# Differential attention with a mixture-of-experts gate on 8 cores: token loads first and from two queues, another choice of experts, 25 down-projection chunks, re-laid engine orders

## The edit

The tokens lie in memory as four contiguous blocks and are loaded first on the SyncE queue, all ahead of Wq and of unit 0. The constants and Wk are issued from the ScalarE queue. The layer statistics come in two batches (5 and 4 tiles, own rows in the first) in place of three, and the low part of Wk moves from GpSimd to VectorE. 34 matmuls on zeros open TensorE's work. The experts are chosen with the instruction that gives the eight largest values and with `match_replace`. The hidden activations lie in a ring over four units, so that the down projection takes 25 chunks (24 of 128 and one of 96) in place of 27 (18 of 128, 9 of 96), with one copy of a unit's transposed chunks. The order of each engine is a written list; in it the own rows, the queries and unit 0 come behind the first token transposes, the keys of each half directly behind the tokens, and the last down projection comes ahead of the output products.

```diff
@@ -39,20 +39,22 @@
 HID = 2 * INTER
 SLOTS = 5
 LOW = {u: ("pool", "pool") for u in range(1, UNITS)}
-TILES = [P, P, HID - 2 * P]
-WARM = 12
+RING = 4
+LAST = HID - 2 * P
+WARM = 34
 LAMBDA_INIT = 0.8 - 0.6 * math.exp(-0.3 * 12)
 EPS = 1e-5
 BIG = 3.0e38
 
 
 C_ID, C_MASK, C_HM, C_DELTA, C_EARLY = 0, P, 2 * P, 2 * P + HEADS, 2 * P + HEADS + R
-C_LOWER, C_MEAN, C_LATE = 0, EXPERTS * EXPERTS, EXPERTS * EXPERTS + HEADS // 2
+C_MEAN, C_LATE = 0, HEADS // 2
...
+def chunks(u):
+
+    first = u // RING * RING * HID
+    a, b = ((v * HID - first) // P for v in (u, u + 1))
+    if u == UNITS - 1:
+        return [(a, P), (a + 1, P), (a + 2, LAST)]
+    return [(c, P) for c in range(a, b)]
+
+
+W2_AT = [sum(len(chunks(v)) for v in range(u)) * P * E for u in range(UNITS)]
...
+ORDER = {
+    "pe": listed("""
+        x_transposed 0, own, queries, keys 0, x_transposed 1, up 0 0, logits, up 0 1, keys 1, values_in 0, values_in 1, scores 0 0, scores 0 1,
+        values_in 2, hidden_t 0, up 1 0, scores 1 0, up 1 1, values_in 3, scores 1 1, transpose 0 0, scores 2 0, up 2 0, down 0, transpose 0 1,
+        up 2 1, hidden_t 1, scores 2 1, transpose 1 0, down 1, scores 3 0, transpose 1 1, up 3 0, hidden_t 2, scores 3 1, transpose 2 0, up 3 1,
+        scores 4 0, transpose 2 1, down 2, hidden_t 3, up 4 0, scores 4 1, transpose 3 0, down 3, transpose 3 1, up 4 1, scores 5 0, up 5 0,
+        scores 5 1, hidden_t 4, up 5 1, weighted_sum 0 0, down 4, up 6 0, transpose 4 0, scores 6 0, scores 6 1, hidden_t 5, up 6 1, up 7 0, down 5,
+        transpose 5 0, weighted_sum 0 1, transpose 6 0, up 7 1, hidden_t 6, weighted_sum 1 0, weighted_sum 1 1, down 6, up 8 0, hidden_t 7,
+        variance, up 8 1, down 7, hidden_t 8, spread, down 8, output 0, output 1
+    """),
+    "act": listed("""
+        wk_parts, normalise 0, own, x_transposed 0, queries, normalise 1, keys 0, x_transposed 1, wv_parts, tanh 0 0, split_up 1 0, logits, lambda,
+        split_up 1 1, keys 1, tanh 0 1, values_in 0, values_in 1, exponentials 0 0, split_up 2 0, tanh 1 0, values_in 2, hidden_t 0,
+        exponentials 0 1, split_up 2 1, tanh 1 1, exponentials 1 0, values_in 3, split_up 3 0, exponentials 1 1, transpose 0 0, transpose 0 1,
+        split_up 3 1, hidden_t 1, exponentials 2 0, tanh 2 0, transpose 1 0, tanh 2 1, exponentials 2 1, split_up 4 0, transpose 1 1, split_up 4 1,
+        hidden_t 2, exponentials 3 0, tanh 3 0, transpose 2 0, split_up 5 0, tanh 3 1, transpose 2 1, exponentials 3 1, split_up 5 1, hidden_t 3,
+        exponentials 4 0, tanh 4 0, transpose 3 0, exponentials 4 1, split_up 6 0, tanh 4 1, transpose 3 1, split_up 6 1, tanh 5 0,
+        exponentials 5 0, hidden_t 4, exponentials 5 1, split_up 7 0, tanh 5 1, tanh 6 0, split_up 7 1, transpose 4 0, hidden_t 5, exponentials 6 0,
+        exponentials 6 1, split_up 8 0, tanh 6 1, tanh 7 0, transpose 5 0, split_up 8 1, transpose 6 0, hidden_t 6, tanh 7 1, tanh 8 0, hidden_t 7,
+        tanh 8 1, hidden_t 8
+    """),
+    "dve": listed("""
+        wk_parts, normalise 0, moments 1, x_transposed 0, normalise 1, lambda_dots, queries, keys 0, x_transposed 1, hidden 0 0, lambda,
+        route_scores, keys 1, route_groups, hidden 0 1, maxima 0 0, route_experts, maxima 0 1, route_weights, maxima 1 0, combine 0, hidden 1 0,
+        maxima 1 1, hidden 1 1, maxima 2 0, combine 1, maxima 2 1, hidden 2 0, hidden 2 1, combine 2, maxima 3 0, maxima 3 1, hidden 3 0,
+        hidden 3 1, maxima 4 0, combine 3, maxima 4 1, hidden 4 0, combine 4, hidden 4 1, maxima 5 0, maxima 5 1, hidden 5 0, combine 5, hidden 5 1,
+        hidden 6 0, maxima 6 0, maxima 6 1, combine 6, hidden 6 1, hidden 7 0, hidden 7 1, l_eps, heads_out 0, heads_out 1, squares, hidden 8 0,
+        variance, hidden 8 1, factors, spread
+    """),
+    "pool": listed("""
+        split_up 1 0, split_up 1 1, set_apart 0 0, split_up 2 0, split_up 2 1, set_apart 0 1, split_up 3 0, split_up 3 1, split_up 4 0,
+        split_up 4 1, split_up 5 0, split_up 5 1, split_up 6 0, split_up 6 1, split_up 7 0, split_up 7 1, split_up 8 0, split_up 8 1
+    """),
+}
...
+                sp.dma_start(xn[:, 2 * n:2 * n + 2], xk[n]).then_inc(d_x[n], 16)
 
             tokens(0)
             tokens(1)
+            sp.dma_start(xo_raw[:, :], xo).then_inc(d_xo, 16)
+            tokens(2)
+            tokens(3)
             sp.dma_start(wraw[:, 0], wq).then_inc(d_wq, 16)
-            tokens(2)
+            sp.dma_start(gw[:, :, :], gate_t).then_inc(d_gate, 16)
+            sp.dma_start(vec[:, :], vecs).then_inc(d_vec, 16)
...
+                n = sum(rows == P for _, rows in chunks(u))
+                sp.dma_start(down_w[:, u % SLOTS, 0:n], w2[W2_AT[u]:W2_AT[u] + n * P * E].rearrange("(p n e) -> p n e", n=n, e=E)).then_inc(d_down[u], 16)
+                if u == UNITS - 1:
+                    sp.dma_start(down_w[0:LAST, u % SLOTS, 2], w2_last).then_inc(d_down[u], 16)
...
             unit_up(0)
-            tokens(3)
-            sp.dma_start(wraw[:, 1], wk).then_inc(d_wk, 16)
-            sp.dma_start(gw[:, :, :], gate_t).then_inc(d_gate, 16)
-            sp.dma_start(vec[:, :], vecs).then_inc(d_vec, 16)
+            sp.dma_start(wraw[:, 2], wv).then_inc(d_wv, 16)
...
+                if ch == 0:
+                    pe.wait_ge(d_early, 16)
+                else:
+                    pe.wait_ge(s_xhi, KH)
+                    pe.wait_ge(s_xlo, KH)
                 for i in range(4 * ch, 4 * ch + 4):
-                    pe.wait_ge((s_xn_v, s_xn_a)[i % 2], 2 - i % 2 + i // 2)
+                    pe.wait_ge((s_xn_v, s_xn_a)[i % 2], i // 2 + 1)
                     for kh in range(KH):
-                        last = nc.tensor.transpose(bank(2 * kh + ch, P, i % 4 * P), xn[:, i, kh * P:(kh + 1) * P], ident)
+                        last = nc.tensor.transpose(bank(2 * kh + 1, P, i % 4 * P), xn[:, i, kh * P:(kh + 1) * P], ident)
...
+                        nc.tensor.matmul(bank(2 * c + ch), wk_hi[:, kh, dims], xn_hi[:, kh, cols], start=kh == 0, stop=False)
+                    for kh in range(KH):
+                        if c == 0 and ch == 0 and kh == 0:
+                            pe.wait_ge(s_wklo, 1)
+                        nc.tensor.matmul(bank(2 * c + ch), wk_lo[:, kh, dims], xn_hi[:, kh, cols], start=False, stop=False)
+                    for kh in range(KH):
+                        if c == 0 and ch == 0:
+                            pe.wait_ge(s_xlo, kh + 1)
+                        last = nc.tensor.matmul(bank(2 * c + ch), wk_hi[:, kh, dims], xn_lo[:, kh, cols], start=False, stop=kh == KH - 1)
...
-                for n, m in enumerate(TILES):
-                    last = nc.tensor.transpose(ps[0:m, B_T * BANK + n * P:B_T * BANK + (n + 1) * P], hid[:, u % 2, n * P:n * P + m], ident)
+                for n, (c, m) in enumerate(chunks(u)):
+                    last = nc.tensor.transpose(ps[0:m, B_T * BANK + n * P:B_T * BANK + (n + 1) * P], hid[:, c * P:c * P + m], ident)
...
-                pe.wait_ge(d_down[u], 32)
+                pe.wait_ge(d_down[u], 32 if u == UNITS - 1 else 16)
                 if u == 0:
                     pe.wait_ge(s_tc, TURN["values_in", NT // 2 - 2] + 1)
-                for n, m in enumerate(TILES):
+                for n, (c, m) in enumerate(chunks(u)):
                     last = nc.tensor.matmul(bank(B_ACC, E), hid_t[0:m, u % 2, n], down_w[0:m, u % SLOTS, n], start=u == 0 and n == 0,
-                                            stop=u == UNITS - 1 and n == len(TILES) - 1)
+                                            stop=m == LAST)
...
+            act.dma_start(c_early[:, :], early).then_inc(d_early, 16)
+            act.dma_start(wraw[:, 1], wk).then_inc(d_wk, 16)
...
-                nc.scalar.activation(hid_t[:, u % 2, 0:2].rearrange("p n r -> p (n r)"), bank(B_T, 2 * P), ACT.Copy)
-                nc.scalar.activation(hid_t[0:TILES[2], u % 2, 2], ps[0:TILES[2], B_T * BANK + 2 * P:B_T * BANK + 3 * P], ACT.Copy).then_inc(s_tc, 1)
+                n = sum(rows == P for _, rows in chunks(u))
+                last = nc.scalar.activation(hid_t[:, u % 2, 0:n].rearrange("p n r -> p (n r)"), bank(B_T, n * P), ACT.Copy)
+                if u == UNITS - 1:
+                    last = nc.scalar.activation(hid_t[0:LAST, u % 2, 2], ps[0:LAST, B_T * BANK + 2 * P:B_T * BANK + 3 * P], ACT.Copy)
+                last.then_inc(s_tc, 1)
...
+            def wk_parts():
+                dve.wait_ge(s_wkhi, 1)
+                nc.vector.tensor_tensor(wk_lo[:, :, :], wraw[:, 1], wk_hi[:, :, :].bitcast(F32), ALU.subtract).then_inc(s_wklo, 1)
+
+            nc.vector.memset(tops[:, :], -BIG)
+            moments(0)
+            moments(1)
+            link(moments_own())
+            variances(0, 5)
+
+            def moments_late(n):
+                moments(2)
+                link(moments(3))
+                variances(5, 4)
...
-            def rank(dst, values, n):
-
```

(151 more changed lines are left out.)

176 lines of the change are left out of this document (44 added, 132 removed).

## The computation

```python
xn = layernorm(x)                                   # x: 1 x 1024 x 256
q, k = (xn @ Wq), (xn @ Wk)                         # 8 heads, two sub-heads of 16 each
v = xn @ Wv                                         # 8 heads of 32
o1, o2 = (causal softmax(q_c k_c^T / 4) @ v for c in (0, 1))
o = o1 - lam * o2                                   # lam from four small vectors
s = (rmsnorm(o) * g * (1 - lambda_init)) @ Wo
# gate: 16 experts of 176 hidden, 2 shared ones, top 4 of the experts in the top 2 of 4 groups
scores = sigmoid(xn @ gate_w.T);  biased = scores + expert_bias
group_scores = biased.reshape(T, 4, 4).max(-1);  keep the 2 best groups
idx = the 4 largest biased scores in them;  w = scores[idx] / sum(scores[idx])
y = sum_e cw[:, e] * ((silu(xn @ w1[e]) * (xn @ w3[e])) @ w2[e])
z = (silu(xn @ sw1) * (xn @ sw3)) @ sw2
out = x + s * silu(y + z)
```

## Baseline

| what | value |
|---|---|
| median of 3 runs | 101.44 us (100.8 to 107.1) |
| the profiled execution | 101.54 us, span 99.8 us |
| spans of the 8 cores | 97.2 to 99.8 us |
| TensorE (PE) busy | 82.4 us, 83% of the span |
| VectorE (DVE) busy | 64.1 us, 64% |
| ScalarE (ACT) busy | 49.6 us, 50% |
| GpSimd (POOL) busy | 44.9 us, 45% |
| moved from memory | 12.29 MB |

### One profiled run, no edit

How to read it: one execution, slowest core, us unless ns; L and a number is a source line. 1 busy time by engine, 2 the same in 40 slices (tenths; PEclk the granted TensorE clock), 3 DMA queues, 4 the chain that set the end, 5 groups by cost and what they waited for, 6 DMA issues and landing times.

```text
span 99.8 us, 1779 instructions; the slowest of 8 cores (97.2 to 99.8 us)
## 1 busy us (share of the span) xinstructions
PE 82.4 (83%) x627; PEld 68.9 (69%) x627; DVE 64.1 (64%) x163; ACT 49.6 (50%) x121; POOL 44.9 (45%) x39
## 2 busy tenths in 40 slices
PE   4912489990899999993999999999999999697550
PEld 1301457760899888982898989979898997495430
DVE  0361665599996199996988888593947346554331
ACT  5002052603553865084895986959686098422010
POOL 3400405599300679500497698935739039006000
PEclk9995555999557999999999999999999999999999
DMA  2778999999998200004701924822000000000001
GB/s 63 157 63 187 395 348 319 260 280 345 322 346 305 106 0 0 0 0 117 316 3 7 341 92 77 356 57 88 0 0 7 7 0 0 0 7 0 0 0 56
DMA packets 5624, 12.53 MB, mean 126 GB/s; under 512 B 912, under 2 KB 2288, under 8 KB 5616
## 3 DMA queue, kind: packets, MB, share of 16 engines
q1 hardware_dynamic: 5616, 12.43, 40.3%
HBM read 12.29 MB, written 0.13 MB: 125 GB/s over the span
## 4 chain that ended last, share of the span: by engine, by line
PE 49%; DVE 18%; DMA 10%; issue 9%; POOL 3%; ACT 3%; SPq 3%; POOLq 2%; ACTq 0%
DMA up_w<-w 10%; PE ps L301 9%; PE ps L302 9%; PE ps L303 9%; PE ps L486 8%; PE ps L375 4%; POOL up_lo L938 3%; PE ps L468 3%; PE ps L357 3%; DVE negmax L761 2%; PE ps L477 2%; DVE rank_a L773 2%; PE ps L500 2%; POOLq L201 2%; DVE xn_lo L718 1%
## 5 line engine op out<-in xcount | busy, mean ns | idle before, releaser
L938 POOL TENSOR_TENSOR up_lo<-up_w,up_hi 128x704 fp32r<-128x704 f32 x16 | 27.3, 1727 | 26.9 <-ACT up_hi L637 26.9
L607 ACT ACTIVATE probs<-ps,negmax 128x1024 f32<-128x1024 f32 (+7 forms) x16 | 11.8, 741 | 3.0 <-DVE negmax L761 3.0
L486 PE MATMUL ps<-down_w,hid_t 128*128 128x256 f32 (+1 forms) x54 | 13.2, 380 | 0.0
L761 DVE TENSOR_REDUCE negmax<-ps 128x1 f32<-128x1024 f32 (+7 forms) x16 | 11.7, 751 | 2.2 <-PE ps L440 2.1
L725 DVE SCALAR_TENSOR_TENSOR th<-th,ps 128x176 f32<-128x176 f32 x18 | 6.0, 336 | 8.9 <-ACT th L568 8.7
L637 ACT ACTIVATE up_hi<-up_w 128x704 fp32r<-128x704 f32 x16 | 11.7, 785 | 0.0
L301 PE MATMUL ps<-up_hi,xo_hi 128*128 128x352 f32 x32 | 11.6, 363 | 0.0
L486 PEld LDWEIGHTS ps<-down_w,hid_t 128*128 128x128 f32 (+1 forms) x54 | 10.0, 190 | 1.0
L302 PE MATMUL ps<-up_lo,xo_hi 128*128 128x352 f32 x32 | 10.3, 323 | 0.0
L303 PE MATMUL ps<-up_hi,xo_lo 128*128 128x352 f32 x32 | 10.3, 322 | 0.0
L629 ACT ACTIVATE hid_t<-ps 128x256 f32<-128x256 f32 x9 | 3.5, 385 | 12.0 <-PE ps L477 12.0
(11 more groups left out here) (125 smaller groups left out, 185.9 us busy)
## 6 DMA issues: line engine op xcount, KB each, us to landing
up_w<-w SPq DMA_DIRECT2D x9, 704.0 KB, 10.3
down_w<-w2ab SPq DMA_DIRECT2D x9, 256.0 KB, 5.9
probs<-xk SPq DMA_DIRECT2D x4, 256.0 KB, 8.2
down_w<-w2c SPq DMA_DIRECT2D x9, 96.0 KB, 7.2
wraw<-wq SPq DMA_DIRECT2D x1, 256.0 KB, 8.6
wraw<-wk SPq DMA_DIRECT2D x1, 256.0 KB, 9.1
wraw<-wv SPq DMA_DIRECT2D x1, 256.0 KB, 7.7
wraw<-wo SPq DMA_DIRECT2D x1, 256.0 KB, 12.3
```

The costliest lines, as they stand in the source:

```text
L486: last = nc.tensor.matmul(bank(B_ACC, E), hid_t[0:m, u % 2, n], down_w[0:m, u % SLOTS, n], start=u == 0 and n == 0, stop=u == UNITS - 1 an ...
L607: last = nc.scalar.activation(probs[:, s % 2, c, first * P:first * P + w], ps[:, base:base + w], ACT.Exp, bias=negmax[:, a, c:c + 1], accu ...
L761: last = nc.vector.tensor_reduce(negmax[:, a, c:c + 1], ps[:, base:base + (a + 1) * P], axis=X, op=ALU.max, negate=True)
L938: pool.tensor_tensor(out=up_lo[:, u % 2, kh], in0=up_w[:, u % SLOTS, kh], in1=up_hi[:, u % 2, kh].bitcast(F32), op=ALU.subtract).then_inc( ...
```

## A guess before measuring

TensorE was taken to bound the kernel from about 25 us on, the change acting most on the opening. Gains of 8.5 us less 1.6 us for new waits gave 6.9 us, from 101.4 to 94.5 us, range 91.0 to 98.0 us.

## On the chip

New time over old: 0.918, so faster.

| what | before | after |
|---|---|---|
| median | 101.69 us (100.8 to 107.1, 4 runs) | 92.86 us (92.56 to 93.21, 4 runs) |
| ratio | 1 | 0.918 [0.911, 0.926] |
| spans of the 8 cores | 97.2 to 99.8 us | 89.2 to 91.4 us |
| mean granted clock of the 8 cores | 0.913 to 0.965 | 0.981 to 1.000 |
| TensorE busy, slowest core | 82.4 us of 99.8 | 81.8 us of 91.4 |

The account below looks back on a forecast made before the run.

Parts of the forecast that it names:

- the opening: Start of the kernel, where TensorE waits for normalised tokens at its lower clock; claimed gains of 2.5, 2.3 and 1.0 us.
- the choice of experts: Routing: ranking all pairs holds VectorE ahead of the first maxima; the shorter choice was to bring about 1.2 us.
- the queries and unit 0: Opening work at clock 0.50, 4.51 us busy; perhaps 1.0 us gained, less sure as TensorE may wait for tokens.
- the new waits: Waits expected in the re-laid orders, for which 1.6 us were taken off the summed gains.
- The idle stretch: TensorE standing still from 22.5 to 25.2 us during VectorE's second-batch statistics; 2.5 us of it taken as gone.
- The clock of the value matmuls: Value matmuls behind the idle time, 4.60 us at clock 0.50; the higher clock was to halve them, 2.3 us.
- The down projection: Three chunks take 1.30 us, so two chunks fewer were to save 0.9 us of bound TensorE time.
- the tail: End of the kernel: the last down projection, 1.31 us, moves under VectorE's and ScalarE's steps, for about 0.6 us.
- The feared slower end: Late low part of Wk delays all tokens, and TensorE waits in seven steps: 104 us; slower by over 2%: 0.03.

## Looking back

### Why the prediction was right

The forecast was 94.5 us, with a range of 91.0 to 98.0 us. Measured were 92.86 us against 101.69 us, ratio 0.918 [0.911, 0.926]. The mechanisms of the opening and of the choice of experts were foreseen; the sizes of three terms were not (the queries and unit 0, the choice of experts, the new waits), and part of the closeness of the number is luck, as the terms below show.

**The main cause.** The kernel before lost time on TensorE in its first 47 us because VectorE came late, twice: with the second batch of normalised tokens, and with the first score maxima and the hidden tile behind them. The change clears both. In the kernel before, making GpSimd wait until the second batch of tokens is normalised (which clears the first) gave a ratio of 0.983, the eight-largest choice of experts alone (which clears the second) gave 0.988, and the two together gave 0.953 [0.949, 0.957]: 4.8 us of the 8.3 us, with loads, orders, zeros and chunks as they were. Taken back singly out of the changed kernel, the all-pairs ranking costs 6.6 to 7.0 us, GpSimd's work beside the normalisation 3.7 to 4.0 us and 22 of the 34 zeros 2.2 to 2.6 us. These do not add up, since each loss hides behind the others or sets them off: behind an idle stretch the clock is also lower. The other 3.5 us (0.953 to 0.918) come from the loads, the orders, the zeros and the 25 chunks together; they were not parted further by runs.

**The idle stretch, forecast to give 2.5 us: right in mechanism and size.** In the kernel before TensorE waited 2.8 us for the second batch of tokens, until 25.2 us, because VectorE's four small statistics steps on 4 columns ran beside GpSimd's operations. TensorE's wait, and from GpSimd's timeline one of the products:

```profile
PE ps L375 <- DVE probs L701: 2.8, 1, 2.8
```

```profile
21.91 1.06 POOL L932 TENSOR_TENSOR qb_lo<-q_lo,c_early 128x512 fp32r<-128x512 f32 x1
```

VectorE's step of 0.98 us that begins at 22.00 us ends at 22.98 us, with this product (22.97 us). The forecast placed all four steps between 22.5 and 25.2 us; only the last begins there. They begin at 19.79, 20.98, 22.00 and 23.02 us and take 1.16, 0.98, 0.98 and 0.97 us, and the two normalisations behind them take 1.96 us together in place of 0.73 us. So the delay starts 2.7 us before TensorE stands still. In the changed kernel each step takes 0.16 us and there is no such stretch. Of the two reasons that the forecast gave, the earlier load of the last tokens and GpSimd's free time, the second is enough: with the loads unchanged and GpSimd alone made to wait, the steps took 0.16 us and the stretch was gone. The Trainium skill, "SBUF — State Buffer", section "Who interferes with whom", says that a VectorE instruction with two SBUF inputs contends with a GpSimd instruction that reads SBUF, and that whichever issues first has the shared ports for its whole length. The trace agrees: steps of 0.16 us took 0.92 to 1.16 us, about the 1.06 to 1.29 us of the GpSimd instruction beside them, and the maxima, which read PSUM, kept their 1.22 us beside GpSimd's subtractions.

**The clock of the value matmuls, forecast to give 2.3 us: right in mechanism, a little large.** On the slowest core 24 value matmuls took 4.7 us behind the idle stretch, nearly all at clock 0.50; in the changed kernel they take 2.9 us (26.9 to 29.8 us) at clock 1.00. That is 1.8 us. The eight transposes ahead of them, which the forecast left out, went from 1.97 to 1.03 us, 0.9 us more. Cores differed: on two of the eight the value matmuls had run at the full clock before, in 3.1 us.

**The queries and unit 0, forecast to give 1.0 us with a doubt: this step failed, they gained nothing.** In the kernel before the slowest core was through with the queries, the first keys, unit 0 and the logits at 22.4 us. In the changed kernel it is through with the same work at 24.2 us, of which 0.9 us are second transposes that now lie in between, so at 23.3 us by this account: 0.9 us later. The mean of the eight cores is 21.7 us before and 21.6 us after. What was gained in clock was paid in a wait, as feared, but the wait was for the own rows: now behind two token loads, they landed at 9.1 us in place of 2.9 us, as the last input of the first batch of statistics, and TensorE waited 2.65 us behind the zeros for the tokens that this batch normalises. Behind this wait the eight query matmuls took 2.08 us; on the seven other cores, which had waited 0.54 to 2.06 us, they took 1.16 us. The longer opening on zeros only keeps this from being worse: with 12 zeros in the changed kernel the first transposes take 1.94 us in place of 1.15 us, and 2.2 to 2.6 us are lost in all. In the kernel before the same 34 zeros gave 0.4 us (ratio 0.996), because TensorE then only waited longer for VectorE.

Together the opening gave 2.8 for the idle stretch, 2.8 for the clock and 0.9 us lost: 4.7 us, and 4.9 us by the time at which both key halves and the first two value parts are done (34.7 and 29.8 us). That this lies near the 5.8 us forecast for the three terms is in part luck, since the third term missed by 1.9 us (0.9 us lost in place of 1.0 us gained), and half of that was made up by transposes that had not been counted.

**The choice of experts, forecast to give 1.2 us: right for the kernel before, mis-sized for the changed one.** Alone in the kernel before it was worth 1.2 us (ratio 0.988). The step that failed is that it was counted as a separate term. With the opening 5 us shorter, VectorE's chain ahead of the first maxima is what TensorE would wait for next: with the all-pairs ranking put back into the changed kernel, TensorE on the slowest core stands idle for 5.4 us between 29.6 and 53 us, where it has no gap otherwise, and the kernel takes 99.84 us. Without this part most of the other gains would have turned into that wait, as happened in the kernel before when GpSimd alone was held back (ratio 0.983). The operation of 1.83 us that the forecast names as the ranking's cost is mostly such a wait too: the same operation on 256 columns took 0.42 us with nothing beside it.

**The down projection, forecast to give 0.9 us, and the tail, 0.6 us: right, the tail a little larger.** The page shows 50 records of down matmuls in place of 54, at 0.217 us of chain each, 0.87 us. From the start of VectorE's step that writes the head factors to the end of the result it takes 4.34 us (84.94 to 89.28) in place of 5.27 us (92.30 to 97.57): 0.93 us.

**The 1.6 us taken off for new waits: too much.** TensorE waits for VectorE's combined probabilities twice, 1.8 us in all, where it waited once for 0.9 us before. The waits of the kernel before, core 2, and of the changed kernel, core 4:

```profile
PE ps L477 <- DVE hid L727: 1.6, 1, 1.6
...
PE ps L519 <- DVE f_rep L856: 1.1, 1, 1.1
PE ps L468 <- DVE probs L831: 0.9, 1, 0.9
```

```profile
PE ps L331 <- DVE probs L644: 2.7, 1, 2.7
PE ps L432 <- DVE probs L764: 1.8, 2, 1.0
...
PE ps L483 <- DVE f_rep L789: 0.2, 1, 0.2
```

So the new orders cost 0.9 us there and nothing in the windows from 17.1 to 53 us. One of these combines took 2.41 us on 640 columns where one on 768 columns took 1.02 us; GpSimd's subtraction ran beside it. The feared slower end, VectorE's list held up by a late Wk, did not come about: Wk was there at 7.7 us, before the own rows at 9.1 us.

The parts read from the traces, 4.9 in the opening, 1.6 for the wait for the hidden tile behind the first maxima, 0.9 for chunks and 0.9 in the tail, less 0.9 for the new wait, give 7.4 us of the 8.4 us between the spans (99.8 to 91.4 us). 1.0 us is not assigned; TensorE's wait for the head factors, which fell from 1.1 to 0.2 us, may be most of it, but no run parts it off. Against the forecast of 6.9 us the opening gave less, and the choice of experts, the tail and the new waits gave more or cost less: the errors went both ways, and a range 7 us wide would have held even if its largest term, the idle stretch, had not come.

### What to carry to other kernels

When an engine stalls, look at what its supplier does meanwhile and who runs beside the supplier: here an operation on 4 columns took 1 us where its arithmetic takes 0.16 us, it was waiting for another engine's instruction, and one wait added to that engine's list removed it. Look for the start of the delay, which lay 2.7 us ahead of the stall. Gains in one chain of suppliers are not a sum: before putting a time on each, ask which wait comes next once this one is gone, since a part worth 1.2 us in the old order (0.988) can carry 7 us of the new one (99.84 against 92.86 us). Keeping TensorE's clock up with work on zeros paid where the work behind it did not then wait (2.2 to 2.6 us in the changed kernel), and gave 0.4 us where it did.

### What the runs showed of the hardware that was not expected

- VectorE's very small operations lose most, for their size, beside GpSimd: with two inputs, 0.16 us became 0.98 us beside products of 1.06 us, and 1.62 us beside subtractions of about 1.7 us. A chain of them loses once for each. A step with one tensor input on 16 columns was held too: 1.04 us beside a product, 0.16 us alone.
- The clock fell behind short idle stretches in the middle of the work and not only at the start: behind 1.85 us of idle time it was 0.56 over the next 3.9 us. It differed between the cores of one run: from 13.1 to 17.1 us it was 0.73 on core 4, which had stood idle for 2.65 us, and 1.00 on core 3, which had stood idle for 1.25 us. The Trainium skill, "TensorE: Matmul & The Clock Gate", section "What's actually happening", says that the throttled state is the default and that activity releases it; the stretches at 0.50 behind idle time agree.
- The eight-largest instruction and `match_replace` took 0.18 us and 0.17 us on 24 columns, with 0.09 us to load the values to match; ranking 16 values by all pairs took operations of 0.42 us on 256 columns when nothing ran beside them.
